# Layer 0 of a four-layer graph network: accumulating scatters replaced by plain scatters into a sorted table

## The chip, the cores and the metric

One core of one Trainium2 chip. The metric is the time of one execution on the device in microseconds (us); the median of several runs is compared. Three runs of the kernel before gave 6204.71, 6210.19 and 6210.28 us.

## The reference, cut to what matters

Four graph layers follow each other, each with a residual connection, on 6250 nodes of 256 features and 100,000 edges that are sorted by `dst`. Only layer 0 is changed:

```python
h = jnp.maximum(_layernorm(x, axis=-1), 0.0)
support = jnp.matmul(h, weight)                       # 6250 x 256
msgs = vals[:, None] * support[cols]                  # cols = dst: 100,000 x 256
out = jax.ops.segment_sum(msgs, rows, num_segments=N) # rows = src, unsorted
x = x + out + bias
```

The rows that are read (`support[dst]`) come in order, the rows that are summed into (`src`) do not. In layers 1 to 3 it is the other way round: they gather by `src` and sum by `dst`.

## The kernel before, in words

The nodes are held as 49 tiles of 128 rows. The edges are cut into blocks of 128, and each step (a block seen from one dst tile) has its 128 edges on the 128 partitions; there are 104 batches of 8 steps, 832 steps in all. `prepare` (L115) copies the edge lists, gathers them by block and writes them to DRAM in the layouts that later stages need, in a chain of dependent DMAs on SyncE's queue (L179 to L208). `nodes` with layer 0 (L323) does layernorm, relu and the product with the weight; `support` stays in SBUF as `agg`. On SyncE it fills four DRAM tables `sums` with zeros meanwhile (L444).

`scatter_edges` (L615) then does, for each step: VectorE builds `S` (one-hot of the local dst, L665) and `M` (which edge has the same src as which, times the weight, L668), and counts for each edge whether an earlier edge of the step has the same src (L672), in which case its row is sent to a spare row (L682). TensorE forms S'M (L695) and multiplies it with the tile of `support` (L701): row j is then the sum of all messages of the step that have edge j's src. ScalarE takes both products out of PSUM (L714, L719), and GpSimd scatters the 128 rows with one indirect DMA that adds in DRAM (L733, `compute_op=ALU.add`). Step g of a batch adds into table g % 4, and a scatter waits until the one before it into the same table has landed (L731), since two additions to one row may not be under way at once. `finish_scatter` (L741) reads the four tables back in 7 chunks of 7 tiles, sums them and adds sum and bias to `x` (L766 to L770).

The order of the work is that of the program on each engine; engines meet only through semaphores. Every stage is a block with a barrier at its end. `relation_edges` (L773, layer 1) is the same edge loop in the other direction: one indirect DMA gathers 128 rows (L803), a one-hot matmul reduces them (L866), and VectorE adds the result to the tile whose number it has loaded into a register (L843).

Of the kernel before, what the change touches and what calls it, by code (L numbers as in the profile page):

```python
# [20 lines left out]
P = 128  # L21
# [6 lines left out]
SC = 7  # L28
# [4 lines left out]
K0 = 4  # L33
H = 8
C = F // H
W = F + 2 * H
# [78 lines left out]
def prepare(nc, t, ins):  # L115

    ctx = ExitStack()
    with ctx:
        def sb(name, shape, dt=F32):
# [21 lines left out]
        flags = sb("flags", [P, SC, P])  # L141
        split, split_c = sb("split", [P, 2, SC]), sb("split_c", [SC, 2, P])
# [6 lines left out]
                 "rep", "split_t", "split_out", "split_min", "split_p"]  # L149
# [3 lines left out]
        with nc.Block() as block:  # L153
            @block.sync
            def _(sp):
# [25 lines left out]
                for k, name in ((LOC, "loc_step"), (SRC, "src_step")):  # L181
                    sp.dma_start(t[name].rearrange("(c p) e -> p c e", p=P), rows[k][:, :, :]).then_inc(s["by_step_out"], 16)
# [25 lines left out]
                sp.dma_start(t["split_row"][0:1, :, :].rearrange("a k s -> a (k s)"), t["split_dram"].rearrange("k s -> (k s)").unsqueeze(0)).then_inc(s["split_out"], 16)  # L208
                sp.wait_ge(s["split_out"], 48)
# [6 lines left out]
            def _(pool):  # L216
# [6 lines left out]
                nc.gpsimd.memset(t["valid"][:, :], 0.0).then_inc(s["zeroed"], 1)  # L223
                kw = dict(allow_small_or_imprecise_dtypes=True)
# [5 lines left out]
                nc.gpsimd.iota(t["spare_row"][:, :], [[0, G]], base=NP, channel_multiplier=1, **kw).then_inc(s["consts"], 1)  # L230
# [18 lines left out]

            @block.vector  # L250
            def _(dve):
# [4 lines left out]
                dve.wait_ge(s["consts"], 9)  # L256
# [22 lines left out]
                nc.vector.scalar_tensor_tensor(rows[IDX1][:, :, :], raw[2][:, :, :], float(NP), rows[SRC][:, :, :], ALU.mult, ALU.add).then_inc(s["by_step"], 1)  # L279

# [41 lines left out]
def nodes(nc, t, ins, layer):  # L322
# [7 lines left out]
    with ctx:  # L330
# [26 lines left out]
        if layer == 0:  # L357
            zero, zero_set = sb("zero", [P, F]), sem("zero_set")
# [49 lines left out]
        with nc.Block() as block:  # L408
            @block.sync
            def _(sp):  # L410
# [29 lines left out]
                if layer == 0:  # L440

                    sp.wait_ge(zero_set, 1)
                    for a in t["sums"]:
                        sp.dma_start(a.rearrange("(t p) f -> p t f", p=P), zero[:, :].unsqueeze(1).to_broadcast([P, NT + 1, F])).then_inc(written[0], 16)  # L444
                    sp.wait_ge(written[0], 16 * K0)
# [10 lines left out]
            if attention:  # L456
                @block.gpsimd
# [54 lines left out]
            def _(dve):  # L512
                link = Chain(dve, chain)
                nc.vector.memset(eps[:, :], 1e-5).then_inc(eps_set, 1)
                if layer == 0:
                    nc.vector.memset(zero[:, :], 0.0).then_inc(zero_set, 1)
# [98 lines left out]
def scatter_edges(nc, t, ins):  # L615
# [7 lines left out]
    with ctx:  # L623
        def sb(n, shape, dt=F32):
            return ctx.enter_context(nc.sbuf_tensor(name + n, shape, dt))

        sem = ctx.enter_context(semaphores(nc, name))
# [4 lines left out]
        srow = sb("srow", [P, 2, G, P])  # L632
        stage = sb("stage", [P, 2, G, FIELDS])
        S, M = sb("S", [P, 2, G, P]), sb("M", [P, 2, G, P])
        SM = sb("SM", [P, 2, G, P])
        unused, count, off = sb("unused", [P, G, P]), sb("count", [P, G]), sb("off", [P, G])
        index = sb("index", [P, 2, G], I32)
        sums = sb("sums", [P, 2, G, F])
        p_sm = [ctx.enter_context(nc.psum_tensor(name + f"psm{i}", [P, 4, P], F32)) for i in range(2)]
        p_sum = [ctx.enter_context(nc.psum_tensor(name + f"psum{i}", [P, 2, F], F32)) for i in range(4)]  # L640
        rows_in = both("rows_in")
        added = [sem(f"added{k}") for k in range(K0)]
        chain, pace, made, indexed = (sem(n) for n in ("chain", "pace", "made", "indexed"))
        sm_done, sm_copied, sum_done, sum_copied = (sem(n) for n in ("sm_done", "sm_copied", "sum_done", "sum_copied"))
        LINKS = 4
        with nc.Block() as block:
            @block.sync
            def _(sp):
                def load(it, u):
                    b = it * 2 + u  # L650
                    freed(sp, made, b - 1)
                    sp.dma_start(srow[:, u, :, :].rearrange("p g e -> p (g e)"),
                                 flat(t["src_step"][span(b * G, G), :]).partition_broadcast(P)).then_inc(rows_in[u], 16)

                batches(sp, load, 2)

            @block.vector
            def _(dve):
                def batch(it, u):
                    b = it * 2 + u  # L660
                    link = Chain(dve, chain, b * LINKS)
                    link(nc.vector.tensor_copy(stage[:, u, :, :], t["edges"][:, span(b * G, G), :]))
                    freed(dve, sm_done, (b - 1) * 2)
                    dve.wait_ge(rows_in[u], it * 16 + 16)
                    nc.vector.tensor_tensor(S[:, u, :, :], stage[:, u, :, LOC].unsqueeze(2).to_broadcast([P, G, P]),  # L665
                                            t["col_no"][:, :].unsqueeze(1).to_broadcast([P, G, P]), ALU.is_equal)
                    for g in range(G):
                        nc.vector.tensor_scalar(M[:, u, g, :], srow[:, u, g, :], stage[:, u, g, SRC:SRC + 1],  # L668
                                                stage[:, u, g, W0:W0 + 1], ALU.is_equal, ALU.mult)

                    for g in range(G):
                        last = nc.vector.scalar_tensor_tensor(unused[:, g, :], srow[:, u, g, :], stage[:, u, g, SRC:SRC + 1],  # L672
                                                              t["earlier"][:, :], ALU.is_equal, ALU.mult, accum_out=count[:, g:g + 1])
                    last.then_inc(made, 1)
                    dve.wait_ge(made, b + 1)

                    link(nc.vector.tensor_tensor(off[:, :], t["spare_row"][:, :], stage[:, u, :, SRC], ALU.subtract))
                    link(nc.vector.tensor_scalar(count[:, :], count[:, :], 0.0, None, ALU.is_gt))
                    link(nc.vector.tensor_tensor(off[:, :], off[:, :], count[:, :], ALU.mult))
                    for k in range(K0):  # L680
                        freed(dve, added[k], (b - 1) * 16 * (G // K0))
                    nc.vector.tensor_tensor(index[:, u, :], off[:, :], stage[:, u, :, SRC], ALU.add).then_inc(indexed, 1)  # L682

                batches(dve, batch, 2)

            @block.tensor
            def _(pe):
                def batch(it, u):
                    b = it * 2 + u
                    tile = tiles_of(nc, pe, t, b)  # L690
                    pe.wait_ge(made, b + 1)
                    for half in range(2):
                        freed(pe, sm_copied, b * 2 + (half - 1))
                        for g in range(4 * half, 4 * half + 4):
                            last = nc.tensor.matmul(p_sm[half][:, g % 4, :], S[:, u, g, :], M[:, u, g, :], start=True, stop=True)  # L695
                        last.then_inc(sm_done, 1)
                    for pair in range(4):
                        pe.wait_ge(sm_copied, b * 2 + (pair // 2 + 1))
                        freed(pe, sum_copied, b * 4 + (pair - 3))
                        for g in range(2 * pair, 2 * pair + 2):  # L700
                            last = nc.tensor.matmul(p_sum[pair][:, g % 2, :], SM[:, u, g, :],  # L701
                                                    t["agg"][:, bass.ds(tile[g], 1), 0:F].rearrange("p a f -> p (a f)"), start=True, stop=True)
                        last.then_inc(sum_done, 1)

                batches(pe, batch, 2)

            @block.scalar
            def _(act):
                def batch(it, u):
                    b = it * 2 + u  # L710
                    for half in range(2):
                        act.wait_ge(sm_done, b * 2 + (half + 1))
                        freed(act, sum_done, (b - 1) * 4)
                        nc.scalar.copy(SM[:, u, 4 * half:4 * half + 4, :], p_sm[half][:, :, :]).then_inc(sm_copied, 1)  # L714
                    for pair in range(4):
# [8 lines left out]
            def _(pool):  # L724
# [12 lines left out]
                for k in range(K0):  # L737
                    pool.wait_ge(added[k], 16 * NBAT * (G // K0))
# [897 lines left out]
```

## Time and profile before

| what | us |
|---|---|
| median of three runs | 6210.19 |
| the profiled execution | 6207.52 |
| its span, first to last instruction | 6205.8 |
| `prepare` | 0 to 123 |
| `nodes` layer 0 | 123 to 213 |
| `scatter_edges` | 213 to 1797 |
| `finish_scatter` | 1797 to 1880 |
| `nodes` layer 1, `relation_edges` | 1880 to 2560, 2560 to 3700 |
| layers 2 and 3 | 3700 to 6206 |

PE is TensorE's matmuls, PEld its weight loads, DVE VectorE, ACT ScalarE, POOL GpSimd, SP SyncE (SPq is its queue, which issues DMAs). A float32 matmul shows as two instructions. An instruction's busy time is counted from its start to its end, so that neighbours overlap; what a stream of them costs is read from start to start.

### The profile page before, as it was taken

What the parts mean: (1) busy time and instruction counts of PE and PEld (TensorE: products, weight loads), DVE (VectorE), ACT (ScalarE), POOL (GpSimd) and SP (SyncE); (2) the same over time, 40 slices, a digit from 0 to 9 for tenths busy, and PEclk for the clock granted to TensorE, in tenths of its full rate; (3) what the DMA queues carried; (4) which work ended last, traced back from release to release, by engine and by line L of the source; (5) the groups of instructions that cost most, each with busy time, mean ns of one, the idle gap of its engine ahead of it and who ended that gap; (6) DMA issues with size and microseconds to landing.
All of it is one profiled execution on the core that took longest, in us unless ns stands there. A gap on an engine that the chain in (4) does not pass through costs nothing. (4 is left out here: it accounts for less than half of the span.)

```text
span 6205.8 us, 72989 instructions
## 1 busy us (share of the span) xinstructions
PE 4102.0 (66%) x13609; PEld 2656.2 (43%) x13609; DVE 3901.3 (63%) x14117; ACT 2016.1 (32%) x5893; POOL 3803.6 (61%) x3491
## 2 busy tenths in 40 slices
PE   1655454455517999878888865666666567777774
PEld 0544444444413444333333333444444345555553
DVE  2444444444443222276666667888888879999998
ACT  0422222222202222200000003555555366777673
POOL 2488888888840000077777753777777457777773
PEclk9877777777758999966566656777878777777776
DMA  5777777777784444433333321444444345555553
GB/s 188 169 107 105 105 108 105 105 108 105 106 188 142 149 143 141 146 105 105 105 105 106 105 73 59 112 112 113 113 113 112 83 135 160 161 161 164 161 162 114
DMA packets 492836, 769.49 MB, mean 124 GB/s; under 512 B 69302, under 2 KB 384076, under 8 KB 492358
## 3 DMA queue, kind: packets, MB, share of 16 engines
q0 software_dynamic: 240736, 445.53, 34.7%
q1 hardware_dynamic: 251702, 319.83, 16.2%
q14 instruction: 292, 2.39, 0.1%
q8 instruction: 106, 1.74, 0.1%
HBM read 505.58 MB, written 265.39 MB: 124 GB/s over the span
## 5 line engine op out<-in xcount | busy, mean ns | idle before, releaser
L965 POOL DMA_INDIRECT a_rows<-head_table,a_index x1664 | 1590.2, 956 | 524.7 <-issue 378.5
L733 POOL DMA_INDIRECT sums<-e_sums,e_index x832 | 1302.0, 1565 | 421.0 <-DMA sums<-e_sums,e_index 189.3
L803 POOL DMA_INDIRECT e_rows<-msg_table,e_index x832 | 786.9, 946 | 1088.4 <-DVE e_index L814 854.7
L1288 PE MATMUL a_psum<-a_rows,a_S 128*128 128x272 f32 (+1 forms) x3328 | 1216.3, 526 | 69.0 <-DVE agg L1183 67.6
L866 PE MATMUL e_psum<-e_rows,e_S 128*128 128x256 f32 x1664 | 867.1, 637 | 188.0 <-DMA e_rows<-msg_table,e_index 113.8
L1288 PEld LDWEIGHTS a_psum<-a_rows,a_S 128*128 128x128 f32 x3328 | 823.5, 264 | 282.6 <-DVE agg L1183 112.7
L695 PE MATMUL e_psm<-e_M,e_S 128*128 128x128 f32 x1664 | 384.3, 424 | 753.3 <-DVE e_unused L672 753.3
L1183 DVE TENSOR_TENSOR agg<-agg,a_psum 128x128 f32 (+2 forms) x3328 | 811.9, 284 | 74.7 <-PE a_psum L1288 57.1
L695 PEld LDWEIGHTS e_psm<-e_M,e_S 128*128 128x128 f32 x1664 | 356.5, 325 | 794.7 <-DVE e_unused L672 794.6
L609 PE MATMUL n_pm<-agg,n_hT 128*128 128x512 f32 x1568 | 686.9, 596 | 0.0
L866 PEld LDWEIGHTS e_psum<-e_rows,e_S 128*128 128x128 f32 x1664 | 387.2, 284 | 668.0 <-DMA e_rows<-msg_table,e_index 283.3
L682 DVE TENSOR_TENSOR e_index<-e_off,e_stage 128x8 int32<-128x8 f32 x104 | 18.0, 173 | 853.8 <-DMA sums<-e_sums,e_index 853.7
L843 DVE TENSOR_TENSOR agg<-agg,e_psum 128x128 f32 x1664 | 381.6, 284 | 274.9 <-PE e_psum L866 267.9
L993 ACT ACTIVATE a_S<-col_no,a_stage 128x128 f32<-128x128 f32 x1664 | 508.0, 388 | 0.1
L1162 DVE TENSOR_TENSOR a_rows<-a_rows,a_bank_top 128x2048 f32<-128x2048 f32 x208 | 471.8, 2268 | 0.0
L609 PEld LDWEIGHTS n_pm<-agg,n_hT 128*128 128x128 f32 x1568 | 295.0, 191 | 352.7 <-issue 352.7
L551 DVE TENSOR_TENSOR n_msg<-n_pm,n_gate 128x512 f32<-128x512 f32 x196 | 135.6, 692 | 492.4 <-PE n_pm L609 492.4
L701 PE MATMUL e_psum<-agg,e_SM 128*128 x1664 | 427.1, 415 | 0.0
L714 ACT COPY e_SM<-e_psm 128x512 f32<-128x512 f32 x208 | 121.9, 586 | 872.8 <-PE e_psm L695 872.8
L470 ACT ACT_TABLE_LOAD x2 | 2.6, 1283 | 1230.1 <-DVE n_var L529 1230.1
L1271 PE MATMUL a_bank_join<-ident,a_join_up 1*72 1x1 f32 x208 | 35.6, 171 | 539.1 <-DVE a_join_down L1087 539.1
L701 PEld LDWEIGHTS e_psum<-agg,e_SM 128*128 128x128 f32 x1664 | 353.0, 219 | 51.5
(227 smaller groups left out, 5603.4 us busy)
## 6 DMA issues: line engine op xcount, KB each, us to landing
msg_table<-n_msg SPq DMA_DIRECT2D x49, 2048.0 KB, 7.5
e_srow<-src_step SPq DMA_DIRECT2D x104, 512.0 KB
a_loc_row<-loc_step SPq DMA_DIRECT2D x104, 512.0 KB
a_rows<-head_table,a_index POOLq DMA_INDIRECT x1664
sums<-n_zero SPq DMA_DIRECT2D x4, 6400.0 KB, 41.1
f_part<-sums SPq DMA_DIRECT2D x28, 896.0 KB
sums<-e_sums,e_index POOLq DMA_INDIRECT x832
e_rows<-msg_table,e_index POOLq DMA_INDIRECT x832, 2.7
```

The lines of the kernel that those rows point to most:

```text
L609: last = nc.tensor.matmul(pm[slot][:, :], hT[:, par, c, :], w[:, c, p * 2 * F:(p + 1) * 2 * F], start=c == 0, stop=c == 1)
L695: last = nc.tensor.matmul(p_sm[half][:, g % 4, :], S[:, u, g, :], M[:, u, g, :], start=True, stop=True)
L701: last = nc.tensor.matmul(p_sum[pair][:, g % 2, :], SM[:, u, g, :], t["agg"][:, bass.ds(tile[g], 1), 0:F].rearrange("p a f -> p (a f)"), s ...
L733: nc.gpsimd.indirect_dma_start(t["sums"][k][:, :], bass.IndirectOffsetOnAxis(ap=index[:, u, g:g + 1], axis=0), sums[:, u, g, :], None, com ...
L803: nc.gpsimd.indirect_dma_start(rows[:, u, g, :], None, t["msg_table"][:, :], bass.IndirectOffsetOnAxis(ap=index[:, u, g:g + 1], axis=0)).t ...
L843: nc.vector.tensor_tensor(row[:, cols], row[:, cols], p_sum[g // 2][:, g % 2, cols], ALU.add).then_inc(added, 1)
L866: last = nc.tensor.matmul(p_sum[g // 2][:, g % 2, :], S[:, u % 2, g, :], rows[:, u, g, :], start=True, stop=True)
L965: nc.gpsimd.indirect_dma_start(rows[:, u, g, 0:F + H], None, t["head_table"][:, :], bass.IndirectOffsetOnAxis(ap=index[:, u, g:g + 1], axi ...
L993: last = nc.scalar.activation(S[:, u, g, :], t["col_no"][:, :], ACT.Abs, bias=stage[:, u, g, LOC:LOC + 1], scale=-1.0)
L1162: nc.vector.tensor_tensor(feats, feats, weight, ALU.mult).then_inc(s["weighed"], 1)
L1183: nc.vector.tensor_tensor(here[:, cols], here[:, cols], p_sum[g % 4][:, cols], ALU.add).then_inc(s["added"], 1)
L1288: nc.tensor.matmul(p_sum[g % 4][:, 0:WL], S[:, u, g, :], rows[:, u, g, 0:WL], start=True, stop=True).then_inc(s["sum_done"], 1)
```

## The change

Layer 0 no longer adds in DRAM. Each message, with its weight, is written as a row of its own to a DRAM table whose rows are ordered by the tile of 128 nodes that its `src` falls into, each tile's share being rounded up to whole blocks of 128 rows; the table is then read back block by block, each block is reduced with a one-hot matmul, and the result is added to the tile of `x`. The 104 batches form five groups (20, 22, 22, 21, 19); two tables alternate between the groups, and group g is read back while group g+1 is written. The row that a message goes to is the start of its tile's share, plus the number of earlier edges of the group with that tile. It is found by matmuls over one-hot rows: `count` keeps one row of counts per batch (`past`), `rank` adds those of the earlier batches and of the earlier edges of the step, `place` picks the column. Each row carries four columns more than its 256 features (1040 bytes); the first is a tag of src and group, so that a row that was not written in this group matches no column of the one-hot. Both tables are filled with zeros first: table 0 from ScalarE's queue in `prepare` (28 pieces of 1024 rows), table 1 from SyncE's in `nodes` (18 pieces) and in the first ten batches (10 pieces).

A group of n batches gives 2n + 12 quads of four blocks to read back: 52, 56, 56, 54 and 50. Those of the first four groups are put into the slots (four to a batch) of the next group, those of the last come after the last batch. Each engine's program is written out by slot:

```diff
+GROUPS = (20, 22, 22, 21, 19)
+RW = F + 4
+FILL_PIECES = (2 * max(GROUPS) + (NT - 1) // 4) // 2
...
 prepare, new block on ScalarE:
+                act.wait_ge(s["rows_in"], 5 * SC * 16)
+                fill(act, t, 0, range(FILL_PIECES), t["filled"][0])
 nodes, layer 0, SyncE and GpSimd:
-                    for a in t["sums"]:
-                        sp.dma_start(a..., zero[:, :]...).then_inc(written[0], 16)
-                    sp.wait_ge(written[0], 16 * K0)
+                    fill(sp, t, 1, range(FILL_EARLY), t["filled"][1])
+                        last = nc.gpsimd.tensor_tensor(t["x"][:, i, :], t["x"][:, i, :], bias[:, :], ALU.add)
...
-def scatter_edges(nc, t, ins):  ...      -def finish_scatter(nc, t, ins):  ...
+def sorted_edges(nc, t, ins):
 SyncE:
+                def load_quad(q):
+                    if r == 0:
+                        for par in range(2):
+                            sp.wait_ge(scattered[par], slots_written(par, first_batch(g) + GROUPS[g]))
+                    freed(sp, s["red_done"], (q - BACK + 1) * 2)
+                    sp.dma_start(back[:, q % BACK, :, :], rows...).then_inc(back_in[q % BACK], 16)
 ScalarE:
+                def take(b, i):
+                    if i == 0:
+                        if b >= 2:
+                            act.wait_ge(scattered[b % 2], slots_written(b % 2, b - 1))
+                        nc.scalar.copy(sent[:, b % 2, :, F], tag[...]).then_inc(s["tagged"], 1)
+                    act.wait_ge(s["msg_done"], b * 4 + i + 1)
+                    for g in (2 * i, 2 * i + 1):
+                        nc.scalar.activation(sent[:, b % 2, g, 0:F], p_msg[i % 2][...], ACT.Copy, scale=weight).then_inc(s["msg_taken"], 1)
+                def select(q):
+                    act.wait_ge(s["local"], q + 1)
+                    for k in range(4):
+                        last = nc.scalar.activation(S[:, q % SR, k, :], t["col_no"][:, :], ACT.Abs, bias=srcl[...], scale=-1.0)
+                    act.wait_ge(s["s_half"], q + 1)
+                    nc.scalar.activation(S[:, q % SR, :, :], S[:, q % SR, :, :], ACT.Relu, bias=t["ones"][:, 0:1], scale=-1.0)
 VectorE, per batch: sort_here and count (one 128x400 tensor_tensor each), place, one_hot twice; per quad:
+                def place(b):
+                    nc.vector.tensor_tensor(chosen[:, :, :], here[:, b % 3, :, :], p_at, ALU.mult)
+                    link(nc.vector.reduce_sum(pos[:, :], chosen[:, :, :], AX.X))
+                    nc.vector.tensor_copy(index[:, b % 4, :], pos[:, :]).then_inc(s["indexed"], 1)
+                def one_hot(b, half):
+                    nc.vector.tensor_scalar(ST[:, n % STR, :], loc_row[:, b % 2, half * HS:(half + 1) * HS], t["row_no"][:, 0:1], None, ALU.is_equal)
+                def localize(q):
+                    nc.vector.tensor_tensor(srcl[:, q % SR, :], back[:, q % BACK, :, F], tile_row[:, g % 2, r:r + 4], ALU.subtract)
+                def add(q):
+                    _, tile = nc.values_load_multi_w_load_instructions(tile_i[0:1, g % 2, r:r + 4], engines=(dve.engine,), ...)
+                    for k in range(4):
+                        freed(dve, s["added"], 4 * q + k)
+                        nc.vector.tensor_tensor(row, row, p_red[k // 2][...], ALU.add).then_inc(s["added"], 1)
 TensorE, per slot: two messages, then the quads that are due:
+                    rank(b + 2)
+                    for i in range(4):
+                        messages(b, i, tile)
+                        for q in due(4 * b + i, 0):
+                            reduce(q)
 GpSimd:
+                for b in range(NBAT):
+                    pool.wait_ge(s["indexed"], b + 1)
+                    pool.wait_ge(s["tagged"], b + 1)
+                    for k in range(G):
+                        pool.wait_ge(s["msg_taken"], b * G + k + 1)
+                        nc.gpsimd.indirect_dma_start(table(g)[:, :], bass.IndirectOffsetOnAxis(ap=index[:, b % 4, k:k + 1], axis=0),
+                                                     sent[:, b % 2, k, :], None).then_inc(scattered[b % 2], 16)
```

Before a group's first batch, `find_buckets`, `keep_counts`, `lay_out`, `compare_ends` and `set_tiles` (some 32 VectorE instructions) prepare its counts, during the group before it; for group 0 they and its 20 `count`s come first of all. ScalarE's `select` runs two slots ahead of the `reduce` of the same quad, `localize` three, `load_quad` four. Beside that: `prepare` writes the local dst as bf16 (`loc_half`) where it wrote `src_step`, and `split_row` is loaded at the start of both `attention_edges` stages, not in `prepare`.

## Rows read from the trace of the kernel before

**Rows 1.** Busy time by stage; columns as its second line says.

```profile
core 0: us, PE busy (x) PEld busy (x) DVE busy (x) ACT busy (x) POOL busy (x), PEclk, DMA share, GB/s
63.00:112.00 49.00, 1.79 (x7) 1.21 (x8) 8.33 (x11) 0.00 (x0) 0.00 (x0) 1.00 0.52 154
213.00:1797.00 1584.00, 790.83 (x3328) 697.96 (x3328) 672.51 (x3121) 365.80 (x624) 1302.02 (x832) 0.72 0.71 104
1797.00:1880.00 83.00, 0.00 (x0) 0.00 (x0) 68.36 (x28) 0.00 (x0) 0.00 (x0) 0.50 0.95 302
1880.00:2560.00 680.00, 659.45 (x1736) 307.14 (x1737) 163.99 (x287) 181.17 (x460) 0.00 (x0) 0.98 0.44 145
2560.00:3700.00 1140.00, 916.50 (x1791) 409.59 (x1789) 729.13 (x2780) 14.48 (x36) 786.89 (x832) 0.62 0.36 104
```

**Rows 2.** GpSimd's scatters: duration ns min/median/max, first and last start; then the timeline.

```profile
L733 POOL DMA_INDIRECT sums<-e_sums,e_index x832: 1550/1553/2517, 229.1 to 1783.2; - x167
...
1693.50 1.55 POOL L733 DMA_INDIRECT sums<-e_sums,e_index  x1 [0.30 <-DMA sums<-e_sums,e_index]
1695.36 1.55 POOL L733 DMA_INDIRECT sums<-e_sums,e_index  x1 [0.30 <-DMA sums<-e_sums,e_index]
```

**Rows 3.** Where the edge loop starts and where the next stage does, timeline.

```profile
213.08 22.98 SPq L652 DMA_DIRECT2D e_srow<-src_step  x5
...
1880.39 1.99 SPq L413 DMA_DIRECT2D agg<-in_L_gnn_weight  x2
```

**Rows 4.** The same view of the gathers of layers 1, 2 and 3.

```profile
L803 POOL DMA_INDIRECT e_rows<-msg_table,e_index x832: 942/946/1028, 2620.0 to 3659.1; - x167
DMA to landing us min/median/max: 2.6/2.7/4.1
...
L965 POOL DMA_INDIRECT a_rows<-head_table,a_index x1664: 940/946/1314, 3847.0 to 6116.0; - x185
```

**Rows 5.** SyncE's queue: zero fills, and the last copies of `prepare`; its end.

```profile
L444 SPq DMA_DIRECT2D sums<-n_zero x4: 457/16934/19055, 124.3 to 158.8; - x4
...
90.93 5.38 SPq L202 DMA_DIRECT2D flag_rows<-flag_rows  x7
...
123.85 0.40 SPq L419 DMA_DIRECT2D n_w<-in_L_gnn_weight  x1
```

**Rows 6.** VectorE: groups by line, and timeline.

```profile
L843 DVE TENSOR_TENSOR agg<-agg,e_psum 128x128 f32 x1664 | 381.6, 284 | 274.9 <-PE e_psum L866 267.9 <-DVE agg L843 5.2
L542 DVE COPY n_hT<-n_pT 128x256 f32<-128x256 f32 x98 | 41.5, 425 | 105.2 <-PE n_pT L589 105.2
...
14.17 0.51 DVE L259 TENSOR_TENSOR prep_below<-prep_lastf,prep_limit 112x336 f32<-112x336 f32 x1
79.48 0.63 DVE L283 TENSOR_SCALAR prep_here<-prep_here 128x896 f32<-128x896 f32 x1
2904.64 0.19 DVE L814 CAST e_index<-edges 128x8 int32<-128x8 f32 x1 [0.74 <-issue]
```

**Rows 7.** ScalarE: timeline.

```profile
1908.15 0.84 ACT L497 ACTIVATE n_msg<-n_pm,n_gate 128x256 f32<-128x256 f32 x2 [4.97 <-PE n_pm L609]
4312.45 2.44 ACT L993 ACTIVATE a_S<-col_no,a_stage 128x128 f32<-128x128 f32 x8
4314.92 1.15 ACT L999 ACTIVATE a_S<-a_S,ones 128x1024 f32<-128x1024 f32 x1
```

**Rows 8.** TensorE: eight matmuls of 128x256, and eight of 128x128, timeline.

```profile
226.26 3.94 PE L701 MATMUL e_psum<-agg,e_SM 128*128 x16
1688.62 3.78 PE L695 MATMUL e_psm<-e_M,e_S 128*128 128x128 f32 x16 [7.72 <-DVE e_unused L672]
230.03 1.95 PE L695 MATMUL e_psm<-e_M,e_S 128*128 128x128 f32 x16
```

More of the change, by code:

```diff
@@ L32 @@
 NBAT += -NBAT % 4
-K0 = 4
 H = 8
 C = F // H
+GROUPS = (20, 22, 22, 21, 19)
+NBK = NT + 1
+RW = F + 4
+FILL_PIECES = (2 * max(GROUPS) + (NT - 1) // 4) // 2
+FILL_EARLY = 18
+FILL_LATE = [range(k, k + 1) for k in range(FILL_EARLY, FILL_PIECES)]
 W = F + 2 * H
@@ L357, in nodes @@
         if layer == 0:
[L358 removed]
+            bias, bias_in, biased = sb("bias", [P, F]), sem("bias_in"), sem("biased")
         if attention:
@@ L612, in _, with first_batch, quads_of, first_quad @@
                 pipeline(pe, turn, multiply)
-def scatter_edges(nc, t, ins):
+def first_batch(g):
+    return sum(GROUPS[:g])
+def quads_of(g):
+    return 2 * GROUPS[g] + (NT - 1) // 4
+def first_quad(g):
+    return sum(quads_of(k) for k in range(g))
+def fill(eng, t, table, pieces, done):
+    for k in pieces:
+        rows = t["sorted"][table][k * 8 * P:(k + 1) * 8 * P, :]
+        eng.dma_start(rows.rearrange("(q p) f -> p q f", p=P), t["zero"][:, :].unsqueeze(1).to_broadcast([P, 8, RW])).then_inc(done, 16)
+def sorted_edges(nc, t, ins):
     name = "e0_"
@@ L640, in scatter_edges @@
[L640 to L645, printed above, removed]
+        NG, GB, KC = len(GROUPS), max(GROUPS) * G, max(GROUPS) + 2
+        BACK, STR, SR = 5, 3, 3
@@ L646, in scatter_edges, with due, slots_written, table @@
+        slot_of = {q: slot for slot, q in quad_at.items()}
+        last_quads = list(range(first_quad(NG - 1), NQ))
+        def due(slot, lead):
+            return [q for q in (quad_at.get(slot + lead),) if q is not None]
+        def slots_written(par, b):
+            return 16 * G * ((b - par + 1) // 2)
+        def table(g):
+            return t["sorted"][g % 2]
         with nc.Block() as block:
@@ L648, in _, with load_row @@
             def _(sp):
[L649 to L655, printed above, removed]
+                def load_row(b):
+                    if b < NBAT:
+                        freed(sp, s["st_made"], 2 * (b - 1))
+                        sp.dma_start(loc_row[:, b % 2, :], flat(t["loc_half"][b * G:(b + 1) * G, :]).partition_broadcast(P)).then_inc(loc_in[b % 2], 16)
@@ L657, in _ @@
             @block.vector
             def _(dve):
[L659 to L682, printed above, removed]
@@ new lines, in _ @@
+                nc.vector.tensor_scalar(part_a[:, :], t["row_no"][0:2, 0:1], -2.0 * P, float(P), ALU.mult, ALU.add).then_inc(s["consts"], 1)
+                dve.wait_ge(s["consts"], 7)
+                find_buckets(0)
+                dve.wait_ge(s["bucketed"], 1)
+                for b in range(GROUPS[0]):
+                    count(b)
+                for b in range(3):
+                    sort_here(b)
+                one_hot(0, 0)
+                one_hot(0, 1)
+                keep_counts(0)
@@ L686, in _ @@
+                for k, q in enumerate(last_quads):
+                    if k == 0:
+                        localize(q)
+                        localize(q + 1)
+                    if q + 2 < NQ:
+                        localize(q + 2)
+                    add(q)
+                dve.wait_ge(s["added"], 4 * NQ)
             @block.tensor
             def _(pe):
-                def batch(it, u):
-                    b = it * 2 + u
-                    tile = tiles_of(nc, pe, t, b)
[L691 to L715, printed above, removed]
-                        act.wait_ge(sum_done, b * 4 + (pair + 1))
-                        for k in ((2 * pair) % K0, (2 * pair + 1) % K0):
-                            freed(act, added[k], (b * 2 + (pair // 2 - 3)) * 16)
-                        nc.scalar.copy(sums[:, u, 2 * pair:2 * pair + 2, :], p_sum[pair][:, :, :]).then_inc(sum_copied, 1)
-                batches(act, batch, 2)
+                def count(b):
+                    g = group_of[b]
+                    o = b - first_batch(g)
+                    k = GROUPS[g] + 2
+                    pe.wait_ge(s["counting"], b + 1)
+                    if o == 0:
+                        freed(pe, s["past_set"], g)
+                    nc.tensor.matmul(p_past[0:k, 0:WID], pick[:, KC - 2 - o:KC - 2 - o + k], ahead[:, b % 2, :, :].rearrange("p g k -> p (g k)"),
+                                     start=o == 0, stop=o == GROUPS[g] - 1).then_inc(s["counted"], 1)
@@ new lines, in reduce @@
+                def reduce(q):
+                    pe.wait_ge(back_in[q % BACK], 16 * (q // BACK + 1))
+                    pe.wait_ge(s["s_made"], q + 1)
+                    for k in range(4):
+                        if k % 2 == 0:
+                            freed(pe, s["added"], 4 * q + k - 2)
+                        last = nc.tensor.matmul(p_red[k // 2][:, k % 2 * F:(k % 2 + 1) * F], S[:, q % SR, k, :], back[:, q % BACK, k, 0:F],
+                                                start=True, stop=True)
+                        if k % 2:
+                            last.then_inc(s["red_done"], 1)
@@ L773, in relation_edges @@
+                for par in range(2):
+                    pool.wait_ge(scattered[par], slots_written(par, NBAT))
 def relation_edges(nc, t, ins):
```

382 lines of the change are left out of this document (311 added, 71 removed).

## The prediction

> **What bounds the kernel now.** I read the table by stage first. The edge loop of layer 0 lasts 1584 us, and in it GpSimd is busy for 1302 us, all of it in 832 scatters; no other engine passes 791 us [rows 1]. Then GpSimd's own rows: a scatter takes 1553 ns, and in the timeline the next one begins 0.30 us after the last has ended, time after time, so the pace is (1783.2 - 229.1) / 831 = 1.870 us [rows 2]. That is the whole loop: 832 x 1.870 = 1556 us. After it come 83 us in which the DMA engines are 0.95 busy at 302 GB/s, the read-back of the four tables [rows 1]. From the first copy of the loop to the first copy of the next stage, the part that the change replaces takes 1880.4 - 213.1 = 1667 us [rows 3].
>
> Last, the stage with the same 832 steps in the other direction. Its gathers take 946 ns and begin every (3659.1 - 2620.0) / 831 = 1.250 us [rows 4]; there too GpSimd alone sets the pace, while TensorE is busy for 917 of 1140 us at a granted clock of 0.62 [rows 1].
>
> **The change part by part.** The sum is made against the profiled execution, 6207.5 us; the median of the three runs is 2.7 us above it.
>
> *The scatters.* No row shows a plain scatter. It lies between the gather (0.946 us, also plain, 128 rows of about a kilobyte, the other direction) and the adding scatter (1.553 us, the same direction); both leave the 0.30 us gap [rows 2, 4]. I take the gather's price, since what is dropped is the adding, and adding is costly elsewhere too. Layer 0's loop and layer 1's both move 104 GB/s, yet the DMA engines are 0.71 busy in the one and 0.36 in the other [rows 1]. So GpSimd needs 8 x 1.250 = 10.0 us a batch; with the other end it needs 8 x 1.870 = 15.0. The wait on the scatter four before goes, and the one that replaces it (ScalarE on the scatters of batch b-2 at slot 0) has most of a batch of time: a gather lands 2.7 us after its issue [rows 4]. Queued behind that wait stand ScalarE's `select`s, and TensorE's reductions behind those.
>
> *What stands beside GpSimd now.* In groups 1 to 4 (84 batches) 218 quads are read back, 2.6 a batch. Per batch:
>
> VectorE: a two-input operation costs 284 ns for 128 columns and 510 for 336, so 1.09 ns a column: 0.58 us for 400, 0.42 for 256 (a copy of 256 from PSUM: 0.425) [rows 6]. `sort_here` and `count` are 1.16 together, `place` 0.58 + 0.58 + 0.19 = 1.35. The two one-hots lie between 0.36 each (896 columns of a one-input operation in 0.63 us [rows 6], by 512/896) and 0.70 (the two-input line at 512); I take 0.9 for both. A quad is one small operation (0.19), four register loads (eight precede the 0.74 us "issue" gap of layer 1's loop [rows 6], so 0.37) and four adds of 256 columns, each waiting for the one before, 0.45: 2.35 us. With 2.6 quads that is 6.1, and the 32 preparing operations of a group at about 0.35 (between the small and the 400-column ones), spread over 21 batches, add 0.5. Sum 10.0 us.
>
> ScalarE: eight evacuations at 0.42, a small copy 0.2, and per quad four one-hots at 0.305 and one 128x512 pass at about 0.7 (1.15 for 1024) [rows 7]: 3.6 + 2.6 x 1.95 = 8.6 us.
>
> TensorE: 8 + 2.6 x 4 = 18.4 matmuls of 128x256 at 0.49 (eight in 3.94 us [rows 8]), 9.0, and about 0.5 for three rank and count matmuls (between 0 and three times 0.49): 9.5 us. That is at 2.4 GHz; the same eight small matmuls take 3.78 us at one place and 1.95 at another [rows 8], which are the two levels of the clock, and at 1.2 GHz a batch would need 19 us. When TensorE has no pause, as in layer 1's node stage (659 of 680 us busy), 0.98 is granted; with pauses, 0.62 and 0.72 [rows 1].
>
> DMA engines: 1.06 MB written, 1.38 MB read back and 0.26 MB of `loc_half` make 2.71 MB, at 302 GB/s [rows 1] 9.0 us.
>
> *SyncE's queue* carries one `loc_half` load and 2.6 quad loads a batch, 0.4 us of issue each [rows 5]. A group's first quad load waits there until all scatters of the group before have landed, and behind it stand the `loc_half` loads, so TensorE's messages. It is issued a batch into the new group, so it holds nothing up while GpSimd is less than a batch behind; if it is more, a few microseconds at four group starts.
>
> So five resources want 8.6 to 10.0 us, all in order, with one to three buffers between them. GpSimd alone would give 10.0; a loop whose partners are all as loaded pays for each wait. I take 11.6 us a batch, an estimate: 1.5 us for the four slots' hand-overs, about 0.4 a slot. Its bounds are 10.0 and, if TensorE were at the low clock half of the time, 14.
>
> *Start and end of the loop.* Group 0 must be counted before anything is written: 20 counts (11.6 us), the preparing work of one group (32 x 0.35 = 11), three `sort_here`, two one-hots and one `place` (4), constants, matmuls and the first messages (5), together 32 us to the first scatter, where it is 229.1 - 213.1 = 16 us now [rows 2, 3]. Group 0's 20 batches have no read-back: 20 x 10.0 = 200 us. After the last scatter the 50 quads of group 4 remain, bound by VectorE's 2.35 us: 117, and 12 for landing, load and the first one-hot: 129 us.
>
> *The fills.* Table 0 is 28 x 1024 rows of 1040 bytes, 29.8 MB, 99 us at 302 GB/s, issued from ScalarE at about 63 us, when `prepare`'s gathers are in. `prepare`'s own chain of copies runs from 67 to 112 us on the same DMA engines, which it keeps 0.52 busy [rows 1]; what it waits for is copies, and shared they take about twice as long. The queue is held as well: of four zero fills of 6.55 MB, the last issue ended at about 178 us, while their 26.2 MB need until 211 at that rate [rows 5], so ScalarE is free when all but some 10 MB are moved, 63 + (19.8 MB and the chain's 25 us) = 154 us, and the barrier comes after that instead of at 123. I take +35 us; 0 if the copies keep their speed and the queue isn't held, +95 if the whole fill goes ahead of the chain. The Trainium skill ("DMA: Bandwidth & Descriptors", Issuing engines are not separate DMA queues) says that a sequencer's time to initiate a DMA is usually small beside the DMA; by that ScalarE would be free at once and the delay nearer 20 us. The SyncE rows with a median of 16.9 us for one issue speak against it here [rows 5]. Table 0 is full by about 190 us, before the first scatter (about 280). Table 1's early 18 pieces replace the 26.2 MB of now in `nodes`, its ten late ones (35 us) lie beside group 0: nothing. If they weren't done by group 1, GpSimd would wait there.
>
> *At nothing:* the bias on GpSimd in `nodes` (under ScalarE's tiles), the bf16 copy in `prepare` (0.6 us), `split_row` moved (a load of 7 KB beside the memsets of `attention_edges`; 2 us each if not).
>
> *Sum:* 35 + 32 + 200 + 84 x 11.6 (974) + 129 = 1370 us in place of 1667: -297. 6207.5 - 297 + 2.7 = about 5910 us.
>
> **The rivals.**
>
> A (forecast): all engines near their limit, 10.6 to 12.9 us a batch: 5820 to 6020.
>
> B: GpSimd sets the pace throughout, as it does in layer 1 with VectorE and TensorE at two thirds and more [rows 1]. 35 + 32 + 832 x 1.250 (1040) + 129 = 1236: -431, 5780 us. Against it: VectorE wants as much as GpSimd, and the others little less. The Trainium skill ("SBUF — State Buffer", SBUF: two separate sides) adds that VectorE's operations in a two-port mode, or with two SBUF inputs, lock GpSimd out of a shared port while it writes DMA descriptors. `one_hot` would be such an operation; by that rule 208 of them at 0.36 to 0.70 us would cost up to 75 to 146 us here, 5850 to 5920. The loop before has eight one-input and one two-input operation of that kind a batch, and its scatters have a mean of 1302 / 832 = 1.565 us against a median of 1.553 [rows 1, 2]: 10 us in all. So the trace bears it out only slightly; I lower B a little for it.
>
> C: the hand-overs cost more, because TensorE pauses between slots and stays at the low clock half of the time: 14 us a batch. 84 x 14 = 1176, sum 1572: -95, 6115 us. For it: the two edge loops of that table have 0.72 and 0.62; against it: a TensorE that falls behind has no pauses, and then 0.98 is granted [rows 1].
>
> D (slower): the price belongs to the scatter, not to the adding, so GpSimd's pace stays 1.870 and all the rest is added work. 35 + 32 + 1556 + 129 = 1752: +85, 6295 us. It decides from a pace of (1667 - 196) / 832 = 1.77 us, a scatter of 1.47. For it: the only scatter in the trace costs that, whatever the load beside it (minimum 1550 [rows 2]). Against it: the DMA shares above. That the change does not do what it says would be this case.
>
> **How the numbers follow.** A 0.55, B 0.15, C 0.15, D 0.13, other 0.02. The time is A's, 5910; its own range 5820 to 6020. The range of 5760 to 6150 leaves out D, the ends of B and C: under 2 in 10. Within 0.2% (12 us, what a measurement of this kernel can tell) lies almost nothing: 0.02. Slower is D and a bad C: 0.14. Faster 0.84.
>
> **What would show it.** In the profile after: the median of GpSimd's indirect DMA in layer 0 (0.95: A, B or C; 1.55: D) and the distance of its starts in group 0 (1.25 us) and later (1.45 in A, 1.25 in B, 1.75 in C). The end of `prepare`, about 158. The first scatter, about 280. The time from the last scatter to the next stage, about 129. The granted clock in groups 1 to 4, 0.8 or more in A. In VectorE's rows, what ends its idle time before the adds: TensorE in C, nothing much in A. The prediction would be wrong if a batch without read-back took more than 10 us, or if the DMA engines, at 9.0 of 11.6 us, held loads back.

## The result and the profile after

The kernel after takes 5921.82 us, the median of four runs (5916.24 to 5931.34), beside 6210.23 for the kernel before: a ratio of 0.9538, 95% interval 0.9521 to 0.9554. The forecast was 5910. The profiled execution took 5924.24 us, its span is 5922.5.

The table by stage of the kernel after, as in [rows 1]: `prepare` with the fill, the loop's start, group 0, groups 1 to 3, group 4, the read-back that remains.

```profile
core 0: us, PE busy (x) PEld busy (x) DVE busy (x) ACT busy (x) POOL busy (x), PEclk, DMA share, GB/s
63.00:171.00 108.00, 7.95 (x44) 6.01 (x44) 18.57 (x24) 0.00 (x0) 0.00 (x0) 0.97 1.04 322
...
263.00:293.00 30.00, 17.07 (x38) 5.73 (x38) 26.22 (x68) 1.04 (x3) 0.00 (x0) 0.50 0.17 55
293.00:500.00 207.00, 127.99 (x406) 79.56 (x404) 77.72 (x181) 69.57 (x186) 156.07 (x161) 0.83 0.53 175
500.00:1240.00 740.00, 620.23 (x2486) 459.95 (x2487) 498.70 (x1330) 510.25 (x1376) 492.68 (x509) 0.93 0.76 233
1257.00:1456.00 199.00, 174.65 (x746) 134.16 (x744) 135.38 (x366) 158.54 (x432) 147.68 (x153) 0.98 0.86 268
1456.00:1594.00 138.00, 113.02 (x400) 69.21 (x400) 88.62 (x253) 99.72 (x250) 0.48 (x1) 0.96 0.69 195
```

No engine is full in groups 1 to 3: TensorE is the busiest, with 620 of 740 us, at a granted clock of 0.93, and GpSimd is down to 493, or some 646 with the 0.30 us that lie between its scatters. So either all wait for each other a little at every step, or for one thing now and then.

GpSimd's scatters answer to [rows 2]. Minimum, median and maximum of one in ns, first and last start; then what ended GpSimd's idle time before them, in us and times:

```profile
L1091 POOL DMA_INDIRECT sorted<-e_sent,e_index x832: 955/963/1213, 293.4 to 1455.5; - x167
its engine sat idle before it (us, times) until:
  issue: 197.9, 612
  ACT e_sent L781: 187.7, 218
```

The scatter costs 0.963 us where it cost 1.553. From the starts of the scatters a batch of eight comes out, first start to first start: 10.32 us in group 0, then 11.65, 11.50, 11.82 and 10.51 in groups 1 to 4. That order is the first clue. Group 4 reads back most per batch (54 quads of group 3 in 19 batches, 2.84; groups 1 to 3 have 2.36, 2.55 and 2.67), and yet it is fast. What it lacks is work for a next group: nothing is left to count or lay out. The second clue is how the excess lies. Of the 84 batches of groups 1 to 4, 41 took 10.5 us or less, 22 over 12 us; these 22 hold 80 of the 95 us by which the batches over 10.5 exceed 10.3.

The timeline of one such batch in group 1 (start, duration, instruction, idle time before it and its releaser), and ahead of it the reductions of an undisturbed quad:

```profile
575.98 1.89 PE L1041 MATMUL e_pred<-e_back,e_S 128*128 128x256 f32 x8
...
582.32 0.98 DVE L922 TENSOR_TENSOR x<-x,e_pred 128x256 f32 x2 [0.21 <-DVE x L922]
583.22 0.65 DVE L899 TENSOR_SCALAR e_ST<-e_loc_row,row_no 128x512 f32<-128x512 bf16 x1
583.79 0.55 DVE L824 TENSOR_TENSOR e_ahead<-e_bucket,e_pconst 128x400 bf16<-128x400 f32 x1
584.40 0.51 PE L996 MATMUL e_ppast<-e_ahead,e_pick 128*24 128x400 bf16 x1 [3.02 <-DVE e_ahead L824]
586.71 3.62 PE L1041 MATMUL e_pred<-e_back,e_S 128*128 128x256 f32 x8
586.95 0.84 ACT L781 ACTIVATE e_sent<-e_pmsg,edges 128x256 f32<-128x256 f32 x2 [2.78 <-PE e_pmsg L1031]
588.22 0.96 POOL L1091 DMA_INDIRECT sorted<-e_sent,e_index  x1 [3.31 <-ACT e_sent L781]
588.77 0.98 DVE L922 TENSOR_TENSOR x<-x,e_pred 128x256 f32 x2 [3.87 <-PE e_pred L1041]
```

Read it from the line with L824 on. VectorE makes `count`'s one-hot (L824) after its adds of the quad before. TensorE has come to `count`'s matmul (L996) in its own order and stands 3.02 us. The four reductions of its next quad (eight instructions) then take 3.62 us, at a granted clock of 0.53 from 586 to 591 us, where those of the undisturbed quad took 1.89, at 1.00 from 575 to 578 us. ScalarE waits for TensorE, GpSimd 3.31 us for ScalarE, VectorE's next adds 3.87 us for the reductions. One wait of 3 us has gone round all four engines. Over groups 1 to 3 (500 to 1240 us) the waits are, in us, times and the longest:

```profile
ACT e_sent L781 <- PE e_pmsg L1031: 218.0, 126, 8.3
POOL sorted L1091 <- ACT e_sent L781: 126.0, 142, 8.1
...
PEld e_ppast L996 <- DVE e_ahead L824: 84.7, 62, 5.2
PE e_ppast L996 <- DVE e_ahead L824: 60.8, 34, 4.5
```

A stall of TensorE has a line for the weight load (PEld) and one for the matmul (PE), so the two are largely the same 85 us.

The ends of the stages, timeline, as in [rows 3, 5]: `prepare`'s last copy, the next stage, the loop, the stage after the loop:

```profile
149.22 1.02 SPq L213 DMA_DIRECT2D split_dram<-prep_split_c  x2
172.46 0.40 SPq L431 DMA_DIRECT2D n_w<-in_L_gnn_weight  x1
260.78 18.01 SPq L744 DMA_DIRECT2D e_loc_row<-loc_half  x3
1593.20 2.26 SPq L425 DMA_DIRECT2D agg<-in_L_gnn_weight  x2
```

And the fill of table 0, issued from ScalarE's queue, as the first line of [rows 5]:

```profile
L650 ACTq DMA_DIRECT2D sorted<-zero x28: 391/3333/9214, 64.0 to 167.8; - x28
```

### The profile page after: what moved, and what is told of

It reads as the page before. It is cut to its first block and busy times, and to the rows that moved or that the text cites. A ratio compares the mean times of both kernels' runs of the same rounds, so it can differ in the third digit from the quotient of the medians.

```text
span 5922.5 us, 78091 instructions
## 1 busy us (share of the span) xinstructions
PE 4370.1 (74%) x14421; PEld 2705.8 (46%) x14421; DVE 4002.2 (68%) x13205; ACT 2500.4 (42%) x7545; POOL 3350.2 (57%) x3541
## 5 line engine op out<-in xcount | busy, mean ns | idle before, releaser
L1091 POOL DMA_INDIRECT sorted<-e_sent,e_index x832 | 807.6, 971 | 387.8 <-issue 197.9
L922 DVE TENSOR_TENSOR x<-x,e_pred 128x256 f32 x1072 | 450.5, 420 | 298.3 <-PE e_pred L1041 141.4
L1041 PE MATMUL e_pred<-e_back,e_S 128*128 128x256 f32 x2144 | 565.0, 401 | 59.3 <-DVE x L922 45.5
L1031 PE MATMUL e_pmsg<-agg,e_ST 128*128 x1664 | 468.2, 416 | 83.1 <-ACT e_sent L781 83.0
L1041 PEld LDWEIGHTS e_pred<-e_back,e_S 128*128 128x128 f32 x2144 | 404.2, 198 | 192.8 <-issue 91.6
L781 ACT ACTIVATE e_sent<-e_pmsg,edges 128x256 f32<-128x256 f32 x832 | 343.9, 467 | 327.6 <-PE e_pmsg L1031 327.1
L1031 PEld LDWEIGHTS e_pmsg<-agg,e_ST 128*128 128x128 f32 x1664 | 333.7, 207 | 151.8 <-issue 110.1
```

The costliest lines, as they stand in the source:

```text
L922: nc.vector.tensor_tensor(row, row, p_red[k // 2][:, k % 2 * F:(k % 2 + 1) * F], ALU.add).then_inc(s["added"], 1)
L1031: last = nc.tensor.matmul(p_msg[i % 2][:, g % 2 * F:(g % 2 + 1) * F], ST[:, n % STR, g % 4 * P:(g % 4 + 1) * P], t["agg"][:, bass.ds(tile[ ...
L1041: last = nc.tensor.matmul(p_red[k // 2][:, k % 2 * F:(k % 2 + 1) * F], S[:, q % SR, k, :], back[:, q % BACK, k, 0:F], start=True, stop=True)
L1091: nc.gpsimd.indirect_dma_start(table(g)[:, :], bass.IndirectOffsetOnAxis(ap=index[:, b % 4, k:k + 1], axis=0), sent[:, b % 2, k, :], None) ...
```

## The experiments

Four questions: what the fill beside `prepare` costs, what made the scatter cheap, what the slow batches wait for, and what bounds the quads after the last scatter.

**The fill out of `prepare`** (`e1_fill`). 

> Nothing of table 0 is filled in prepare: SyncE issues its 28 pieces in the nodes stage, ahead of 6 pieces of table 1, and 22 pieces of table 1 come late, beside group 0. Theory (the fill beside prepare's chain of copies is pure loss, about 48 us of longer prepare, and the nodes stage and group 0 have room for it): prepare ends near 124 us again, the rest keeps its length, the time falls by 40 to 48 us, to about 5875 to 5882. Rival (the bytes must go somewhere and only move: the first scatter then waits for table 0, or group 1 for table 1): the gain is under 25 us, with GpSimd idle before its first scatters or at the start of group 1.

```diff
-            @block.scalar
-                act.wait_ge(s["rows_in"], 5 * SC * 16)
-                fill(act, t, 0, range(FILL_PIECES), t["filled"][0])
...
 nodes, SyncE:
+                    fill(sp, t, 0, range(FILL_PIECES), t["filled"][0])
-FILL_EARLY = 18
+FILL_EARLY = 6
```

Measured: 5884.68 us (5881.26 to 5892.54), -37, between the two. Its timeline: the next stage begins at 123.31 us, as before the change, so all 49 us of `prepare` are back. But the first scatter comes only 30 us earlier (263.1), because the queue held the end of `nodes`. All fills of this kernel, then its timeline:

```profile
L646 SPq DMA_DIRECT2D sorted<-zero x56: 422/3067/3796, 124.3 to 441.1; - x56
```

```profile
123.31 0.40 SPq L426 DMA_DIRECT2D n_w<-in_L_gnn_weight  x1
...
223.18 6.22 SPq L646 DMA_DIRECT2D sorted<-zero  x2
230.46 0.37 DVE L920 CAST e_ones<-ones 128x128 bf16<-128x128 f32 x1 [21.52 <-PEq L70]
```

SyncE takes 3.07 us to issue one piece of 1.065 MB, 347 GB/s; from 130 to 225 us the DMA engines moved 336 GB/s, so here the issue goes at the pace at which the data move. The last early piece ended at 229.4 us, and VectorE, done long before, sat idle for 21.5 us at the barrier.

**All of table 1 beside group 0** (`e7_fill_all_late`). 

> As e1_fill, but no piece of table 1 is issued in the nodes stage: all 28 come beside group 0, two a batch in its first eight batches. In e1_fill the nodes stage's tiles were done at about 210 us while SyncE was still issuing fills, 3.07 us each, until 229.4, and all engines waited for it. Theory (SyncE's issuing of the last 6 pieces, 18 to 20 us, is what is left in that stage): the loop starts near 211 us and the first scatter comes at 241 to 246, the time falls by another 15 to 20 us to 5865 to 5870. Rival (the pieces only move on: GpSimd waits for table 0 before its first scatter or for table 1 before group 1, or the loads that stand behind two fills a batch hold up TensorE in group 0): within 8 us of e1_fill's 5884.7, with batches over 11 us in group 0 or an idle GpSimd at the start of group 1.

```diff
-FILL_EARLY = 6
-FILL_LATE = [range(6, 8), range(8, 10)] + [range(k, k + 1) for k in range(10, FILL_PIECES)]
+FILL_EARLY = 0
+FILL_LATE = [range(2 * k, 2 * k + 2) for k in range(8)] + [range(k, k + 1) for k in range(16, FILL_PIECES)]
```

The mechanism held for the start: the first scatter came at 243.6 us, 19.5 earlier, and group 0 kept 10.33 us a batch. Whether the time followed stays open. By the medians it did not: 5878.11 us (5874.23 to 5888.14), -7 where 15 to 20 were expected. But the kernel before, run beside it, took 6217.09 us, where it had taken 6209.10 beside `e1_fill`; the ratio, 0.945 (0.9435 to 0.9466) beside 0.948 (0.9464 to 0.9496), makes it some 19 us, and the two intervals just meet. In the profiled execution, the slowest of the four, the last scatter came 6.6 us earlier: of the 19.5 us, 9 had gone in group 1, whose batches took 11.78 us instead of 11.37, and 4 in the other groups. That is not the rival's wait for table 1: the first batches of group 1 took 10.1 us. It is not shown to be `count`'s wait either, which in group 1 is as long in `e1_fill` (34.6 us at the weight load) as here (33.6). The kernel after, with no fill beside group 1, has 11.65 there, so a difference of this size may have nothing to do with the fills.

**The scatter that adds** (`e2_add`). 

> The same kernel with scatters that add; from group 2 on the rows are added to what the group two before left in the table, so the values are not the reference's. Theory (the adding is what the old scatter paid for): a scatter takes 1.55 us of GpSimd, 1.87 us from one to the next, the loop becomes bound by GpSimd again at 15 us a batch, and the time is about 5922 + 104 x (15.0 - 11.2) = 6315 us. Rival (the price came from four scatters on the same rows in flight, from the old table's order or from the wait on the scatter four before, none of which is here): a scatter stays at 0.96 us and the time within 40 us of 5922.

```diff
-                                                     sent[:, b % 2, k, :], None).then_inc(scattered[b % 2], 16)
+                                                     sent[:, b % 2, k, :], None, compute_op=ALU.add).then_inc(scattered[b % 2], 16)
```

Measured: 6320.53 us, one run. Its scatters:

```profile
L1091 POOL DMA_INDIRECT sorted<-e_sent,e_index x832: 1542/1545/1936, 294.3 to 1851.6; - x167
```

The pace is (1851.6 - 294.3) / 831 = 1.874 us, that of the kernel before [rows 2], with another table, another order, rows four columns longer and no wait on the scatter four before. The addition alone (`compute_op=ALU.add`) makes 0.58 us of GpSimd's time a scatter; between the plain scatter and the gather [rows 4] there are only 0.02.

**The count's matmul later** (`e3_count_later`). 

> TensorE's count of the batches ahead is issued in slot 0 of the next batch, where it stood in slot 2 of its own, so that VectorE has two slots more for the one-hot that it reads. Theory (the time of groups 1 to 3 above group 4's 10.5 us is TensorE waiting in order at that matmul, and what follows it at the low clock): groups 1 to 3 fall from 11.65 to 10.5 to 10.8 us a batch, the count matmul's wait on VectorE goes from about 145 us to under 40, and the time falls by 55 to 75 us, to about 5850 to 5865. Rival (VectorE's own work for counting and laying out is what groups 1 to 3 have more of, and it is late wherever the matmul stands): within 12 us of 5922.

```diff
-                        if i == 2:
-                            for b_ in counts_at[b]:
+                        if i == 0 and b:
+                            for b_ in counts_at[b - 1]:
                                 count(b_)
```

Measured: 5865.58 us (5857.95 to 5868.9), -56, ratio 0.9449 (0.9433 to 0.9464). VectorE does the same work in the same places; only the place of 84 small matmuls in TensorE's order has changed. The same waits from 500 to 1240 us (the line on the rank matmul is the next one of that kind):

```profile
ACT e_sent L781 <- PE e_pmsg L1031: 130.6, 111, 7.5
...
PEld e_prank L1014 <- issue: 85.5, 68, 6.3
POOL sorted L1091 <- ACT e_sent L781: 74.8, 151, 6.8
...
PEld e_ppast L996 <- issue: 15.9, 47, 0.7
```

The count's waits on VectorE (84.7 and 60.8 us) no longer appear. ScalarE waits longer for scatters to land, 50.7 us instead of 6.1, so a part of its waiting has moved to GpSimd's side. Groups 1 to 3 take 698.0 us instead of 757.7, a batch 10.74, within the expected 10.5 to 10.8; batches over 12 us in groups 1 to 4 fall from 22 to 9, and the granted clock of the stretch rises from 0.93 to 0.97.

**The rank matmuls later too** (`e8_count_and_rank_later`). 

> As e3_count_later, and TensorE's two rank matmuls, which waited for VectorE's sort of the last slot at the head of a batch, ahead of its messages, are issued behind the messages of slot 0. Theory (what is left above 10.3 us a batch in groups 1 to 3 is the same kind of wait at another matmul): TensorE's waits at the rank matmuls, about 147 us between 500 and 1240 us in e3_count_later, fall under 60, groups 1 to 3 to 10.2 to 10.5 us a batch, the time by another 15 to 35 us to about 5830 to 5850. Rival (VectorE's load sets what is left, or its place, which now waits for the rank matmuls, takes over the wait): within 8 us of e3_count_later's 5865.6.

```diff
-                    rank(b + 2)
                     for i in range(4):
                         messages(b, i, tile)
+                        if i == 0:
+                            rank(b + 2)
```

Measured: 5851.0 us (5844.14 to 5853.27), ratio 0.9421 (0.9407 to 0.9436): -15 against `e3_count_later`, the low end of what was expected. The waits at the rank matmuls fell from 147 to 87 us (both kinds of line added), not under 60; groups 1 to 3 take 687.8 us, 10.58 a batch, where at most 10.5 was expected.

**The laying out in four pieces** (`e5_count_and_layout`). 

> As e3_count_later, and VectorE's laying out of the next group, 16 operations in one piece of about 6 us at the end of a batch, is cut into four pieces, one in each slot of that batch. Theory (TensorE waits for the adds behind that piece, and GpSimd for TensorE, 6 to 7 us at each of four group ends, minus what each of the four pieces costs by itself): the batches of 13 to 17 us near the end of groups 1 to 3 fall to 10.5 to 12, the time by another 12 to 22 us below e3_count_later, to about 5844 to 5854. Rival (four pieces make four shorter waits of the same sum): within 6 us of e3_count_later's 5865.6.

```diff
-                                if o == n - 4:
-                                    lay_out(g + 1)
+                        if g + 1 < NG and o == n - 4:
+                            lay_out(g + 1, i)
```

Measured: 5866.42 us (5865.69 to 5866.51), ratio 0.9433 (0.9418 to 0.9449), not to be told from `e3_count_later`, and in the profiled executions the last scatter comes 4 us later than there: this speaks for the rival. The theory had taken one lump for its cost. The lump is real; in `e3_count_later` the adds behind it begin at 929.05 us, TensorE's reductions stand 5.63 us for them, and GpSimd 6.85:

```profile
930.18 3.75 PE L1041 MATMUL e_pred<-e_back,e_S 128*128 128x256 f32 x8 [5.63 <-DVE x L922]
936.11 0.96 POOL L1091 DMA_INDIRECT sorted<-e_sent,e_index  x1 [6.85 <-ACT e_sent L781]
```

Cut up, the worst batches of groups 2 and 3 fell from 17.1 and 15.7 us to 13.6 and 13.5, but group 1 got a batch of 12.9 that it had not had, and groups 1 to 3 together took 702.3 us beside 698.0.

**The register loads earlier** (`e4_registers_early`). 

> VectorE loads the four tile numbers of the next quad into registers after the third add of this one, where they were loaded ahead of the first add. Theory (part of the 0.44 us between the adds of two quads is the register loads): a quad of the tail falls from 2.49 to 2.1 to 2.3 us, the tail by 10 to 20 us, the groups by a little more, 5890 to 5910 in all. Rival (that gap is the wait for TensorE, whose two sums stand in buffers used twice a quad, or the way of a semaphore): no change, within 8 us of 5922.

```diff
+                        if k == 2 and q + 1 < NQ:
+                            ahead_of[q + 1] = tiles_of_quad(q + 1)
```

Measured: 5908.57 us (5897.3 to 5914.13), -13, inside the expected range for the whole, but the quad fell only from 2.487 to 2.393 us, where 2.1 to 2.3 was expected. The gap between two quads' adds went from 0.31 to 0.21 us. The rest is VectorE's own: four adds of 0.42 and gaps of 0.14, 0.21, 0.14, 0.21 make 2.39. By the profiled execution groups 1 to 4 gained 16 us, from the starts of their scatters, the tail 4, and the later stages, which the edit doesn't touch, lost 6.

**Together** (`e6_three_parts`, `e9_four_parts`). 

> The count matmul later (e3), all fills late (e7) and the registers early (e4), in one kernel. Theory (three causes in three places; the fills' last 13 us in e7 were lost again to the count's waits in group 1, which are gone here): against after -56 (count), -57 (fills: 50 us from the first scatter 243.6 instead of 293.4, and what lies behind it), -5 in the tail and -5 in the groups (registers), together about -115, 5800 to 5815 us. Rival (the gains overlap, as the fills beside group 0 delay what the others gain): 5830 or more.

> As e6_three_parts, and the rank matmuls behind the messages of slot 0, as in e8. Theory as there: 15 to 35 us below e6_three_parts, 5770 to 5795 us. Rival: within 8 us of e6_three_parts.

Measured: 5811.68 us (5803.4 to 5814.63), ratio 0.936 (0.9347 to 0.9373), and 5796.22 us (5791.46 to 5800.32), ratio 0.9332 (0.9319 to 0.9344). The first is inside the expected 5800 to 5815: from `e3_count_later` to `e6_three_parts` it is -54, of which the first scatter at 244.6 instead of 294.1 us accounts for 49.5, and group 1 took 10.32 us a batch. Whether something that `e7_fill_all_late` had lost came back, as the theory has it, is not shown: the three gains measured alone, 56, 44 and 13 us, already add up to 113, and together they gave 110. The rank matmuls give 15 us again, just outside the expected 5770 to 5795. `e9_four_parts` is the fastest kernel of this study, 0.979 of the kernel after. Its stages are group 0, groups 1 to 3, group 4 and the tail, columns as in the first table:

```profile
244.00:451.00 207.00, 136.09 (x408) 87.51 (x406) 78.36 (x183) 69.56 (x186) 154.80 (x160) 0.80 0.84 262
451.00:1136.00 685.00, 617.75 (x2555) 455.16 (x2556) 507.94 (x1360) 518.03 (x1405) 503.02 (x520) 0.97 0.82 255
1136.00:1334.00 198.00, 177.12 (x745) 136.64 (x743) 135.19 (x366) 158.54 (x432) 146.60 (x152) 0.96 0.85 270
1334.00:1468.00 134.00, 113.61 (x400) 69.82 (x400) 89.22 (x254) 99.74 (x250) 0.22 (x1) 0.95 0.70 201
```

Of its 84 batches in groups 1 to 4, 75 take 10.5 us or less: GpSimd sets the pace there, as in rival B. Its 503 us in groups 1 to 3, with 0.30 us between any two of 520 scatters, make 659 of 685.

## Why the prediction was right, and where its steps were not

Sign and size were right: the span fell by 283.3 us where 297 were forecast (286 in the steps below; the other stages together took 3 longer). Step by step, forecast and measured (groups 1 to 4 up to the end of the last scatter):

| step | forecast us | measured us |
|---|---|---|
| `prepare` longer | 35 | 48.6 (172.46 - 123.85) |
| loop start to first scatter | 32 | 32.6 (293.4 - 260.8) |
| group 0 | 200 | 206.3 |
| groups 1 to 4 | 974 | 956.8 |
| last scatter to next stage | 129 | 136.7 |
| the sum, in place of 1667 | 1370 | 1381 |

That the sum came so near is in part luck: four steps took 28 us more than forecast, groups 1 to 4 took 17 less, and these for another reason than the one given.

*The scatter.* "I take the gather's price" held: 0.963 beside 0.946 us [rows 4]. `e2_add` shows why, and takes rival D away: it is the adding. A batch without read-back took 10.3 us, not 10.0, because GpSimd's steps came every 1.27 us and the slots' ends were not quite free. The prediction had named more than 10 us there as a sign that it was wrong; the sign came, by 0.3 us a batch, 6 us in all.

*11.6 us a batch.* The size was right (11.39), the reason wrong. "1.5 us for the four slots' hand-overs, about 0.4 a slot" is not there: half of the batches, with some 2.3 quads read back in the mean, took 10.1 to 10.5 us. Most of the excess was one in-order matmul. The prediction went through what every engine has to do and what stands behind each new wait on SyncE and ScalarE, but not behind the wait that `count` adds to TensorE's order; that is the step that was missing. Moving it gave back 60 of the 757.7 us of groups 1 to 3, which lie 87 above 65 batches of 10.32; the rank matmuls gave back another 10. That the work behind such a wait runs at the low clock (3.62 us for 1.89) was seen, but how much of the 60 us it is, no run tells apart. Rival C's condition, the low clock half of the time, did not come: 0.93. Its other sign did, in part: VectorE's adds waited 117 us for TensorE between 500 and 1240 us (75 in `e3_count_later`).

*The fill.* The mechanism held, the size not: 48.6 instead of 35. The forecast had ScalarE free at 154 us with 10 MB still to move, and the barrier soon after. The chain's last copy was issued at 149.2 instead of 109.7 us, and the last of the edges was turned at 162; ScalarE's last issue ended at 171, and the stage at 172.5. So 39.5 of the 48.6 us are the chain's, which shared the DMA engines with the fill, and the last 9 are the queue's. When the last issue ended, 2.4 MB of the fill's 29.8 were left to move, by the packets in the trace, and not the 10 MB that the forecast took over from four fills of 6.55 MB. The rates agree: from 63 to 171 us the DMA engines moved 322 GB/s, 34.8 MB, which is 27.4 MB of the fill and some 7.5 of the chain (154 GB/s for 49 us in [rows 1]). The Trainium skill ("DMA: Bandwidth & Descriptors", Issuing engines are not separate DMA queues) calls the time to initiate a DMA usually small relative to the DMA itself; the row of ScalarE's queue disagrees: the median of its 28 issues is 3.33 us, as long as 1.065 MB take at 322 GB/s. `e1_fill` shows the same of SyncE, with 3.07 us.

*The tail.* 2.49 us a quad for 2.35 forecast: the adds took 0.421 us and not 0.45 with its wait, but stood 0.14 to 0.31 us apart.

*B's second condition.* The Trainium skill ("SBUF — State Buffer", SBUF: two separate sides) says that VectorE operations in a two-port mode lock GpSimd out of a shared port, so that it cannot write descriptors; for those with two SBUF inputs, which the prediction put beside them, it limits the lock to GpSimd instructions that read SBUF. The 207 scatters that overlap a `one_hot` took 0.994 us in the mean, the other 625 0.963: 6 us in all, where the prediction had priced that rule at up to 75 to 146. No run isolates it.

## What to carry to other kernels

When work is interleaved on engines that run in order, list for each new instruction which engine's result it waits for and what that engine does just before; a small matmul that stood two slots too early cost 56 us here, though no engine was full. If a busy share of 84% comes with a few long batches rather than with all a little longer, look for one wait and move it before counting operations. A bulk fill held its issuing queue here for nearly as long as its data took to move: put such a fill where nothing behind the queue, the barrier included, is waiting.

## What was not expected

In the new loop GpSimd pauses at steps 112 apart, 14 batches: counted from 0, the kernel after has a gap of 2.0 to 2.1 us before the scatters 113 and 337, of 2.31 before 225, 561, 673 and 785 and of 3.37 before 449, and `e2_add` has 2.8 to 3.4 us before 225, 449, 561 and 785. The profile names no releaser for them. The loop before has no gap above 0.57 us anywhere, and layer 1's gathers in the kernel after have 0.30 to 0.31 at the same steps. The cause stays open; no run tries it. The seven pauses make 16.7 us.
